# Eight front and two back batches in each round of the plain sums of a graph network kernel

**Profiler page.** One profiled execution on the slowest core, in us unless ns is written; L12 is line 12 of the kernel. 1 busy time (PEld: TensorE's weight loads), 2 busy tenths in 40 slices (PEclk: granted clock), 3 DMA queues, 4 the chain that ended last, 5 costly groups with the idle time before them and its releaser, 6 DMA issues. The chain is left out here.

```text
span 9800.1 us, 222735 instructions
## 1 busy us (share of the span) xinstructions
PE 6962.1 (71%) x65965; PEld 5476.1 (56%) x65965; DVE 7012.9 (72%) x11424; ACT 4648.3 (47%) x13918; POOL 5185.0 (53%) x6131
## 2 busy tenths in 40 slices
PE   9776666766667566699666766685668666867777
PEld 7544444444444455599544644474447544756666
DVE  7544444444444577799877986698769766989997
ACT  0244444444444466644577047604760576068920
POOL 0255555555555455533355555554556555558864
PEclk9975555555555555555566976696669766965587
DMA  9355555555322488544464966495649564945476
GB/s 334 97 146 144 162 150 144 151 160 146 87 65 67 125 270 273 185 122 122 138 228 158 339 238 225 151 359 206 226 150 358 202 227 160 357 162 201 168 260 213
DMA packets 1102396, 1880.72 MB, mean 192 GB/s; under 512 B 440329, under 2 KB 618690, under 8 KB 1101610
## 3 DMA queue, kind: packets, MB, share of 16 engines
q1 hardware_dynamic: 774326, 1166.49, 38.6%
q0 software_dynamic: 224928, 446.16, 12.6%
q10 hardware_dynamic: 102612, 261.44, 7.8%
HBM read 1162.29 MB, written 928.60 MB: 213 GB/s over the span
## 5 line engine op out<-in xcount | busy, mean ns | idle before, releaser
L520 POOL DMA_INDIRECT messages_in_parts<-WORK,goal x1850 | 2016.3, 1090 | 1262.5 <-ACT WORK L705 678.7
L496 POOL DMA_INDIRECT edge_rows<-WORK x1664 | 1601.1, 962 | 1730.6 <-DVE WORK L1131 1269.5
L951 PE MATMUL psum<-BIG,WORK 128*128 x11840 | 1598.7, 303 | 955.8 <-ACT WORK L705 392.6
L1249 DVE TENSOR_TENSOR WORK<-WORK,psum 128x1024 bf16<-128x1024 uint8 x1480 | 1710.6, 1216 | 699.6 <-remote 523.9
L705 ACT CAST WORK<-psum 128x432 bf16<-128x432 f32 (+1 forms) x4440 | 1777.5, 551 | 669.8 <-remote 462.2
L951 PEld LDWEIGHTS psum<-BIG,WORK 128*128 128x128 bf16 x11840 | 1128.7, 130 | 1425.3 <-issue 1123.6
L545 POOL TENSOR_TENSOR BIG<-BIG,WORK 128x48 f32 x2220 | 1150.4, 518 | 1027.1 <-DVE WORK L1315 394.6
L575 ACT ACTIVATE BIG<-psum,minus 128x128 f32<-128x128 f32 (+3 forms) x1664 | 876.4, 527 | 1529.8 <-PE psum L867 651.8
L1045 DVE TENSOR_TENSOR WORK<-lane_k,slot_part 128x1024 bf16<-128x1024 bf16 x2220 | 1549.6, 730 | 23.7 <-remote 13.0
L979 PE MATMUL psum<-WORK 128*128 128x144 bf16 x14800 | 1260.7, 235 | 331.6 <-DVE WORK L1045 271.0
L865 PE MATMUL psum<-WORK 99*128 99x128 bf16 (+3 forms) x1664 | 771.0, 463 | 908.8 <-ACT BIG L575 663.9
(11 more groups left out here) (184 smaller groups left out, 10235.9 us busy)
## 6 DMA issues: line engine op xcount, KB each, us to landing
WORK<-messages_in_parts SPq DMA_DIRECT2D x1850, 288.0 KB, 4.5
WORK<-parts_by_slot SPq DMA_DIRECT2D x444, 640.0 KB
messages_in_parts<-BIG ACTq DMA_DIRECT2D x37, 2880.0 KB
WORK<-blocks_by_edge SPq DMA_DIRECT2D x416, 256.0 KB
edge_rows<-BIG ACTq DMA_DIRECT2D x1, 76960.0 KB, 218.6
BIG<-edge_rows SPq DMA_DIRECT2D x74, 1040.0 KB
BIG<-whole_messages SPq DMA_DIRECT2D x370, 193.5 KB, 2.4
whole_messages<-BIG ACTq DMA_DIRECT2D x37, 1920.0 KB
```

The source lines that it names most:

```text
L496: pool.indirect_dma_start(rows_dram, bass.IndirectOffsetOnAxis(ap=at_stage[g][:, j:j + 1], axis=0), row_buf[g][:, j, :], None).then_inc(s_ ...
L520: pool.indirect_dma_start(unit_dram, bass.IndirectOffsetOnAxis(ap=goal[1 - d][:, t:t + 1], axis=0), msg[c].rearrange("p k f -> p (k f)"), ...
L951: m = pe.matmul(o, select[c % GB][:, k, :], V3[:, ds(b * W3, W3)], start=True, stop=True)
L1249: m = v.tensor_tensor(SEL[c % GB], part_of_batch, here_p.to_broadcast([128, T * K]), ALU.is_equal)
```

**Timings so far.**

| what | value |
|---|---|
| median of 3 runs | 9807.29 us (9781.93 to 9842.47) |
| the profiled execution's own time | 9801.86 us |
| its span in the profile | 9800.1 us |
| mean granted TensorE clock | 0.65 of full speed |
| TensorE busy | 6962.1 us (71%) |
| VectorE busy | 7012.9 us (72%) |
| GpSimd busy | 5185.0 us (53%) |
| ScalarE busy | 4648.3 us (47%) |
| DMA queue of SyncE | 1166.49 MB, 38.6% of 16 engines' span |

**Task.**

```python
# x [12500, 48], src, dst [212500] int32, edge_attr_48 [212500, 48], edge_weight [212500]
x = layernorm(x + (1 + eps) * x + segment_sum(relu(x[src] + edge_attr_48), dst))      # edge pass
# two rounds of h = segment_sum(w * h[dst], src), w from the degrees                  # plain, plain
x = layernorm(x + h)
h = relu(segment_sum(x[src], dst) @ w_rel1 + x @ w_root1 + b1)                        # plain
x = layernorm(x + segment_sum(h[src], dst) @ w_rel2 + h @ w_root2 + b2)               # plain
x = layernorm(x + relu(segment_sum(edge_weight * (x @ w)[src], dst) + b))             # weight
```

**Patch.** It acts on the sums of the plain passes and the weight pass. Round i takes the front batches 8i to 8i+7 at places 0-3 and 5-8 of the ring, and two back batches, 296+2i and 297+2i, at places 4 and 9. A table computed once says which batches are used, and the load of a batch that isn't is skipped by a condition in a register. The one-hots have ten buffers in place of five. VectorE makes those of the front batches only; ScalarE makes those of the back batches, as Abs(part - lane) for each k and then Relu(1 - ...) over all. VectorE's reduction of a pair moves from two batches behind the one-hot to four. GpSimd reads the block numbers twice a round. The part rows of the next pass wait for the last sum.

```diff
+FRONT = 8
+BACK_AT = (4, 9)
+BACK = len(BACK_AT)
...
+        onehot_of = [WORK[:, c * T * K // 2:(c + 1) * T * K // 2].bitcast(BF16).rearrange("p (m k) -> p m k", k=K)
+                     for c in range(RING)]
...
+        def front_of(c):
+
+            return c - sum(b < c for b in BACK_AT)
+
+        def in_round(i, c):
+
+            return PAIRS * FRONT + i * BACK + BACK_AT.index(c) if c in BACK_AT else i * FRONT + front_of(c)
...
                 def load_messages(i):
+                    if kind != "edge":
+                        sp.load(used_regs[0:FRONT], batch_used[d][0:1, ds(in_round(i, 0), FRONT)])
+                        sp.load(used_regs[FRONT:RING], batch_used[d][0:1, ds(in_round(i, BACK_AT[0]), BACK)])
+                        is_used = [sp.snap(r, min_val=0, max_val=1) for r in used_regs]
                     for c in range(RING):
...
-                            sp.dma_start(msg[c].rearrange("p k f -> p (k f)").unsqueeze(1), unit_v[:, ds(i * RING + c, 1), :])\
-                                .then_inc(s_gath[c], 16)
+                            sp.dma_start(msg[c].rearrange("p k f -> p (k f)").unsqueeze(1), unit_v[:, ds(in_round(i, c), 1), :],
+                                         cond=is_used[FRONT + BACK_AT.index(c) if c in BACK_AT else front_of(c)]).then_inc(s_gath[c], 16)
...
+                    wait_past(sp, s_sum, q * BATCHES)
                     for s in range(2):
                         load_parts(0, s)
...
-                for t in range(BATCHES + LAG):
+                for i in range(PAIRS if kind != "edge" else 0):
+                    t, b = in_round(i, 0), in_round(i, BACK_AT[0])
+                    front_blocks = load_blocks(pool, sum_regs[0:FRONT], batch_block[d][0:1, t:t + FRONT])
+                    back_blocks = load_blocks(pool, sum_regs[FRONT:RING], batch_block[d][0:1, b:b + BACK])
+                    for c in range(RING):
+                        add_sum(i * RING + c, back_blocks[BACK_AT.index(c)] if c in BACK_AT else front_blocks[front_of(c)])
+                for t in range(BATCHES + LAG if kind == "edge" else 0):
...
+                def back_onehots(i):
+
+                    nth = (q - 1) * PAIRS + i
+                    t = in_round(i, BACK_AT[0])
+                    wait_past(act, s_back, (nth - 1) * BACK)
+                    act.copy(back_part[nth % 2], slot_part[d][:, t:t + BACK, :]).then_inc(s_lone, 1)
+                    act.wait_ge(s_lone, nth + 1)
+                    for j, c in enumerate(BACK_AT):
+                        if i > 0:
+                            act.wait_ge(s_sum, q * BATCHES + (i - 1) * RING + c + 1)
+                        for k in range(K):
+                            m = act.activation(onehot_of[c][:, :, k], lane_mk[:, :, k], ACT.Abs,
+                                               bias=back_part[nth % 2][:, j, k:k + 1], scale=-1.0)
+                        m.then_inc(s_away, 1)
+                        act.wait_ge(s_away, nth * BACK + j + 1)
+                        act.activation(onehot_of[c], onehot_of[c], ACT.Relu, bias=ones[:, 0:1], scale=-1.0).then_inc(s_back, 1)
...
+                if kind != "edge":
+                    act.wait_ge(s_sel, (q + 1) * BATCHES)
+                    act.wait_ge(s_mcopied, BATCHES)
+                    for i in range(PAIRS):
+                        back_onehots(i)
...
                             for k in range(K):
-                                m = pe.matmul(sum_bank(c), onehot[c % GB][:, :, k], msg[c][:, k, :], start=k == 0, stop=k == K - 1)
+                                m = pe.matmul(sum_bank(c), onehot_of[c][:, :, k], msg[c][:, k, :], start=k == 0, stop=k == K - 1)
...
+                step(v.tensor_scalar(chosen[:, :], batch_no[:, :], stop[:, 0:1], None, ALU.is_ge))
+                product()
+                step(v.tensor_scalar(batch_used[o][:, :], bank[7][0:1, 0:BATCHES], float(NB), None, ALU.is_lt))
+                v.sem_inc(s_known, 1)
...
+                def front_onehot(n, c):
+
+                    wait_past(dve, s_sum, n + (q * BATCHES - (RING - 1)))
+                    equal(onehot_of[c], lane_mk, slot_part[d][:, in_round(n // RING, c), :]).then_inc(s_oh, 1)
...
+                else:
+                    for n in range(BATCHES + 4):
+                        if n < BATCHES and n % RING not in BACK_AT:
+                            front_onehot(n, n % RING)
+                        if n % 2 == 1 and n >= 5:
+                            reduce_pair(n - 5)
```

More of the change, by code:

```diff
@@ L143, in gnn_program @@
         batch_block = [sb(f"batch_block{k}", [1, BATCHES], I32) for k in range(2)]
+        batch_used = [sb(f"batch_used{k}", [1, BATCHES], I32) for k in range(2)]
         slot_part = [sb(f"slot_part{k}", [128, BATCHES, K], BF16) for k in range(2)]
@@ L210, in gnn_program @@
         pair_sum = [carve(P, [2, D]) for _ in range(GB)]
+        back_part = [carve(P, [BACK, K]) for _ in range(2)]
         used[0] = GB * T * K // 2
@@ L286, in gnn_program @@
         s_taken = sem("sums_taken")
+        s_known = sem("used_batches_known")
+        s_away, s_back = sem("distances_ready"), sem("back_onehots_ready")
+        s_lone = sem("back_parts_widened")
         s_var, s_std = sem("variance_ready"), sem("deviation_ready")
@@ L331, in half_bank, with fronts_before @@
             return bank[2 * (t % 3) + k // KA]
+        def front_of(c):
+            return c - sum(b < c for b in BACK_AT)
+        def in_round(i, c):
+            return PAIRS * FRONT + i * BACK + BACK_AT.index(c) if c in BACK_AT else i * FRONT + front_of(c)
+        def fronts_before(q):
+            return BATCHES + (q - 1) * FRONT * PAIRS
         def plain_before(q):
@@ L402, in _ @@
             load_rows(2)
+            sp.wait_ge(s_known, 2)
+            used_regs = [sp.alloc_register(f"batch_used{k}") for k in range(RING)]
             for q, (d, kind) in enumerate(PASSES):
@@ L484, in _ @@
                                pattern=[[-1, 128]], channel_multiplier=1).then_inc(s_const, 1)
-            sum_regs = [pool.alloc_register(f"sum_block{k}") for k in range(BLOCKS)]
+            sum_regs = [pool.alloc_register(f"sum_block{k}") for k in range(RING)]
             def scatter_rows(i):
@@ L840, in _ @@
                 product(bank[7][0:1, 0:BATCHES], ones[0:NB, 0:1], begun[:, :])
+                product(bank[7][0:1, 0:BATCHES], ones[0:NB, 0:1], chosen[:, :])
             product(bank[1][0:NB, 0:NB], first[SRC][:, :], ident[0:NB, 0:NB], True)
@@ L966, in sum_batches @@
                         pe.wait_ge(s_gath[c], i * 16 + (q * PAIRS + 1) * 16)
-                        pe.wait_ge(s_oh, n + 1)
+                        if kind == "edge":
+                            pe.wait_ge(s_oh, i * RING + (c + 1))
+                        elif c not in BACK_AT:
+                            pe.wait_ge(s_oh, i * FRONT + (front_of(c) + 1 + fronts_before(q)))
+                        else:
+                            pe.wait_ge(s_back, i * BACK + (BACK_AT.index(c) + 1 + (q - 1) * BACK * PAIRS))
                         if kind == "edge":
@@ L1327, in take_low, with take_onehot @@
                     v.tensor_tensor(z_low[t % GB], rest[t % GB], z_middle[t % GB], ALU.subtract).then_inc(s_low, 1)
[L1329 to L1342, removed]
+                def take_onehot(o):
+                    dve.wait_ge(s_mcopied, o + 1)
+                    wait_past(dve, s_sum, o + (q * BATCHES - (GB - 1)))
+                    equal(onehot[o % GB], lane_mk, slot_part[d][:, o, :]).then_inc(s_oh, 1)
+                def front_onehot(n, c):
+                    wait_past(dve, s_sum, n + (q * BATCHES - (RING - 1)))
+                    equal(onehot_of[c], lane_mk, slot_part[d][:, in_round(n // RING, c), :]).then_inc(s_oh, 1)
+                if kind == "edge":
+                    for t in range(BATCHES + 1):
+                        if t < BATCHES:
+                            take_rest(t)
+                        if t >= 1:
+                            take_onehot(t - 1)
+                        if t < BATCHES:
+                            take_low(t)
+                else:
+                    for n in range(BATCHES + 4):
[3 more added lines that the diff above has]
+                            reduce_pair(n - 5)
                 dve.wait_ge(s_added, (q + 1) * BATCHES)
```

**Estimate beforehand.** With TensorE, VectorE, ScalarE and GpSimd between 6.8 and 7.3 us a round, it expected 7.5 us in place of 8.26: 0.7 us off each of 185 rounds, 130 us, giving 9675 us in a range of 9590 to 9800.

**Outcome.** The kernel now needs 7.7% more time.

The changed kernel took 10556.38 us (median of 10 runs, 10525.99 to 10616.8), the kernel before 9810.02 us beside it. The ratio is 1.0768, 95% interval 1.0742 to 1.0795: 746 us slower. The profiled execution after has a span of 10588.9 us, 789 us more than the one before.

The account below looks back on a forecast made before the run.

Parts of the forecast that it names:

- 0.7 us off each of 185 rounds: Sums of the five non-edge passes: a round of ten batches falls from 8.26 to 7.5 us, 130 us in all.
- the forecast's price of ScalarE's work: Back-batch one-hots: eight 48-column activations at 0.22 us back to back cost 2.3 us; with a 1.06 us Relu, 3.4 to 3.5.
- The rival that the forecast named: ScalarE's activations don't overlap: 4.2 us with waits, round 8.6 us, kernel 9870 us; no chance of its own given.
- Register loads on SyncE: In each round of the sums, register loads on SyncE and GpSimd may cost some of the gain; no size given.
- GpSimd's chain: Adds in the sums run one after another, 0.48 us each; if all ten wait 0.25 us, 7.3 us a round.
- 7.5 us a round: Expected round of ten batches in the sums, with four engines between 6.8 and 7.3 us and little slack between them.
- VectorE's round: In the sums, eight one-hots and five reductions make about 7.0 us of VectorE work a round.
- 294 used batches: Three batches a block, 294 of 370, all in front; back batches load nothing, DMA falls to 6.6 us a round.
- ScalarE's round: In the sums, two ScalarE one-hots with the copy take about 7.2 us a round.
- the later load of the part rows: The next pass's part rows are loaded later, behind other work; no size given.

**Why the prediction was wrong.**

The forecast was 9675 us in a range of 9590 to 9800 us; measured were 10556 us. Its sum took 0.7 us off each of 185 rounds; from 8.26 to 7.5 us it is 0.76 us, 141 us in all, a small slip beside what follows.

**The main cause is how ScalarE writes its one-hots.** A one-hot is made by eight Abs over 128 columns, which write one bf16 every 16 bytes, and a Relu. The eight take 5.03 us; with their operands laid out contiguously on both sides they take 2.45 us, and with only the reading contiguous 5.04 us, so it is the writing. Laid out contiguously on both sides and changed in nothing else, the kernel went from 1.077 to 1.010 times the time before. In the changed kernel a one-hot costs 6.2 us in place of 3.6, two of them and the copy of their part numbers make a round of ten batches 12.44 us, against 8.3 before, and ScalarE, with 1.2 us of idle time in 160, sets it.

The step that failed is the forecast's price of ScalarE's work, "eight should cost 2.3 us" for the eight Abs, 3.4 to 3.5 us a one-hot and 7.2 us a round. It was taken from activations whose columns lie side by side, 0.37 us alone and less back to back. For such columns it was right within 0.15 us. It was carried over to a tile with a step of 16 bytes, where one comes every 0.56 us and is 1.08 us long. The rival that the forecast named, activations that don't overlap, gave 4.2 us a one-hot, a round of 8.6 us and 9870 us; also too little, and by another mechanism, for at 1.08 us every 0.56 they do overlap. The Trainium skill, in "ScalarE: Activation LUTs", section "What ACT_TABLE_LOAD costs", gives 280 ns and 0.833 ns a column for an activation with a bias operand, less 93 ns back to back; an estimate by it is 387 ns and 294 ns for 128 columns, and with both sides contiguous the trace shows 390 ns, and 2.45 us for eight, so it agrees there. The Trainium skill's "SBUF — State Buffer", section "Door 1: The DMA port swizzle", says that accesses pay once each one falls in a new line of 16 bytes, but counts a step of 8 bf16, which is this one, as still free. The runs agree with the first and not with the second: in a row of eight, 128 columns take 0.56 us each written in such steps, about 0.43 read in them and 0.30 with neither.

**Register loads on SyncE were named, and given no size.** The forecast said that they "may cost some". Each round has two register reads, and each load has a condition and takes longer to issue; with the loads they fill 8.9 us of SyncE's sequencer in a round. Behind ScalarE's 12.44 us this cost nothing: in 160 us of a summing half of the changed kernel SyncE waited 45.5 us for sums. With ScalarE's one-hots contiguous a round took 8.97 us, and it fell to 8.14 when the reads, the conditions and the loads of the back batches were left out of the program. With VectorE making all ten one-hots the kernel was 1.2 per cent slower than before, at 8.98 us a round, and without the reads and conditions 8.71. Saving 76 loads a pass relieved the DMA engines (share 0.83 in place of 1.0) and overloaded the engine that issues them.

**GpSimd's chain was sized at 7.3 us a round.** It is 8.14 to 8.71 us. The second block-number read of each round comes straight after the first, and the adds stop for 0.89 us where the gap is else 0.25, which is 0.64 us a round. An add mostly takes 0.29 to 0.77 us, on average 0.49 us in the kernel with contiguous one-hots and plain loads (8.14) and 0.54 where VectorE makes all ten (8.71), where the forecast had 0.48. The kernel before showed this in another of its sums: there an add took 0.574 us with 0.255 us ahead of it, 8.3 us for ten, and GpSimd had no slack. With ScalarE contiguous and SyncE free the kernel was at 0.9986 (0.9965 to 1.0007) of the time before. So the forecast's 7.5 us a round wasn't reached even with its ScalarE term met.

**The clock was not in the forecast.** In the profiled executions the products after two of the sums ran at 1.2 GHz in place of 2.4 and took 55 us more. Together with 740 us in the sums that is 795 us; the two spans differ by 789 us, as the part ahead of the first sum was 10 us shorter and other parts together 4 us longer. But the medians differ by 746 us. The same sum is too large, by 39 to 49 us, in every one of these kernels: with ScalarE contiguous it gives 112 + 55 = 167 us and 123 were measured, with VectorE making all ten 114 + 55 = 169 us and 130, that one with plain loads 65 + 55 = 120 us and 79, and the kernel with contiguous one-hots and eight plain loads -27 + 55 = 28 us and -13. So how much the clock costs in an ordinary execution is open, and whether the kernel before kept its full clock in the later runs is too, since no trace of them was taken.

**What held:** VectorE's round (7.1 us measured with contiguous one-hots and plain loads, 7.0 said), 294 used batches, all in front, ScalarE's round where its one-hots are contiguous (7.3 us, 7.2 said), and the later load of the part rows: from the last sum to the next scatter it is 57.6, 30.4 and 52.5 us at the first three ends of sums, against 58.4, 30.5 and 52.5 before.

Not shown: why the read and the write of a strided row slow down by just these amounts; why the products ran at the lower clock, as TensorE was busy 22.38 of the last 28 us of the sums in one of the kernels where they did, and 22.95 before; and how much time GpSimd's two reads, the ring of ten one-hots in place of five and the later reduction cost each, since none of them was taken away by itself.

**What to carry to other kernels.**

Price an instruction from one with the same access pattern, not only with the same function and size: the rows name shapes, and a step between elements stands in the code alone. When work moves off the fullest engine, add up the queues too, issue by issue: a sequencer that is never counted as busy can be the next limit, and a skipped transfer is not free (0.52 us of SyncE here, against 0.67 for an issued one before). Read a chain's length in more than one stretch: GpSimd's adds took 0.48 us in one sum of the kernel before and 0.57 in another. And look at what follows the stage: the same products ran at half the granted clock in every changed kernel, and no run shows why.

**What the runs showed of the hardware.**

- ScalarE over 128 columns of bf16, eight in a row: 2.45 us contiguous, 3.52 us with reads in steps of 16 bytes, 5.04 us with writes in such steps, 5.03 us with both.
- A row of registers read from on-chip memory mostly takes 0.47 to 0.53 us on SyncE and 0.52 to 0.57 us on GpSimd. A load on condition costs SyncE 0.77 us in place of 0.67, and 0.52 us where it is skipped.
- A GpSimd add of 128 x 48 starts at the earliest 0.25 us after the one ahead has ended, and mostly takes 0.29 to 0.77 us.
- TensorE's granted clock stayed at 0.50 through 60 us in which it was busy nearly without a gap, after sums that kept it busy 17.60 of their last 28 us. After 22.38 of 28 us it was at 0.50 in the same products too, and after 22.95 of 28 us it was at 1.00 in 27 us of them, behind 11 us at 0.66 and 0.72.
